# Eight-core Mamba-style scan with a top-2 expert layer: norm two tiles ahead, up weights in quarters, decay rows on ScalarE's queue, output weights cast in DRAM

### Which function is being tuned?

```python
xn = _layernorm(x)
# branch 1: z, xBC, dt = xn @ in_proj_w.T  (4096 + 4352 + 64 columns)
xBC = silu(conv(xBC) + conv_b)              # causal, 4 taps
dt = clip(softplus(dt + dt_bias), 0, 100)
# scan over tokens in chunks, 64 heads of 64, state 128:
Y_diag = einsum('bcln,bcsn,bhcls,bcshp->bclhp', Cc, Bc, exp(segsum(Ac)), Xc)
Y_off = einsum('bcln,bchpn,bhcl->bclhp', Cc, prev_states, exp(A_cum))
y = Y_diag + Y_off + x * D
y = norm_w * (y * rsqrt(mean(y * y) + EPS)) * silu(z)
attn = y @ out_proj_w.T
# branch 2: 8 experts, the best 2 per token
logits = tanh(xt @ Wg1.T) @ Wg2.T           # top 2, softmax of the two
h = silu(einsum('td,ehd->teh', xt, Wup) + bup)
down = einsum('teh,eoh->teo', h, Wdown) + bdown
ffn = einsum('te,teo->to', scores, down)
return x + attn + ffn
```

### Which lines change?

In stage 1 the statistics, the scale and the cast of a tile are issued one tile earlier than before, and SyncE's order of loads and stores follows. In stage 2 each up-weight half becomes two quarters with a semaphore and a gather each; a quarter is gathered again once its matmuls are done, and the matmuls wait for one quarter at a time. The decay rows of stage 3 are issued by ScalarE behind its exponential. The wait for stage 2's x stores goes from the end of that stage to the start of stage 3. In steps 40 to 111 of the scan 24 DMAs copy output blocks 1 to 3 from float32 to a bf16 tensor in DRAM; stage 4 loads from there on ScalarE's queue. At step 117 the first tile of stage 4's inputs (`ygc0`, `ya0`, `yb0`) is loaded into the space of a z-weight buffer.

```diff
-        self.wup_h = [self.din(f"wup{h}", [EXP * 128, WROW // 2]) for h in range(2)]
+        self.wup_h = [self.din(f"wup{q}", [EXP * 128, WROW // 4]) for q in range(4)]
         self.wdn_h = [self.din(f"wdn{q}", [EXP * 128, WROW // 4]) for q in range(4)]
...
+        self.wob_h = self.dint("wob", [3, 128, 32 * 512], BF16)
...
+        self.late = self.sb("late", [128, KT * 512], BF16, mid, side="right")
+        self.ygc0 = self.late[:, 0:I4]
+        self.ya0, self.yb0 = [self.late[:, I4 + b * D:I4 + (b + 1) * D] for b in range(2)]
         self.phase3()
...
+    def gather_rows(self, e, last, t, ya, yb):
+        b = t % 2
+        for y, sem, c in ((ya, self.s_ya[b], t), (yb, self.s_yb[b], NTT + t)):
+            e.indirect_dma_start(y, None, self.ys_h,
+                                 bass.IndirectOffsetOnAxis(self.sli[:, c:c + 1], 0),
+                                 bounds_check=last, oob_is_err=False).then_inc(sem, 16)
...
+            def store_z(t):
+                for j in range(2):
+                    n = 2 * t + j
+                    e.wait_ge(s_z, n + 1)
+                    e.dma_start(self.zs_h[t * 128:(t + 1) * 128, j * 512:(j + 1) * 512],
+                                z16[n % 4][:, :]).then_inc(s_zst[n % 4], 16)
+
+            for t in range(NTT):
                 if t + 3 < NTT:
                     e.wait_ge(s_ap, t + 1)
                     e.dma_start(xt[t % 3][:, :], self.x_h[(t + 3) * 128:(t + 4) * 128, :]
                                 ).then_inc(s_x[t % 3], 16)
-                if t >= 1:
-                    for j in range(2):
-                        n = 2 * (t - 1) + j
-                        e.wait_ge(s_z, n + 1)
-                        e.dma_start(self.zs_h[(t - 1) * 128:t * 128, j * 512:(j + 1) * 512],
-                                    z16[n % 4][:, :]).then_inc(s_zst[n % 4], 16)
+                e.wait_ge(s_hi, t + 1)
+                e.dma_start(self.xnr_h[t * 128:(t + 1) * 128, :],
+                            hi[t % 2][:, :]).then_inc(s_hst[t % 2], 16)
+                if t >= 2:
+                    store_z(t - 2)
+            store_z(NTT - 2)
+            store_z(NTT - 1)
...
+            def cast_hi(t):
+                b = t % 2
+                e.wait_ge(s_ap, t + 1)
+                if t >= 2:
+                    e.wait_ge(s_thi, 2 * (t - 1))
+                    e.wait_ge(s_hst[b], 16 * (t // 2))
+                e.tensor_copy(hi[b][:, :], xnf[b][:, :]).then_inc(s_hi, 1)
+
+            def sub_lo(t):
+                b = t % 2
+                e.wait_ge(s_hi, t + 1)
+                if t >= 2:
+                    e.wait_ge(s_tlo, 2 * (t - 1))
+                e.tensor_tensor(lo[b][:, :], xnf[b][:, :], hi[b][:, :],
+                                ALU.subtract).then_inc(s_lo, 1)
+
+            def evict_hi(t):
+                for j in range(2):
+                    e.wait_ge(s_thi, 2 * t + j + 1)
+                    e.tensor_copy(self.xnT[:, 8 * j:8 * j + 8, t * 128:(t + 1) * 128],
+                                  pb[j][:, :].bitcast(BF16).rearrange("p (k c) -> p k c", k=8)
+                                  ).then_inc(s_evh, 1)
+
             e.memset(epsc[:, :], EPS_LN).then_inc(s_prep, 1)
             stats(0)
+            nb(0)
+            stats(1)
+            cast_hi(0)
+            nb(1)
             e.wait_ge(s_c, 32)
             e.tensor_copy(wsmv[:, :, 64:72], wg1v).then_inc(s_prep, 1)
             e.wait_ge(s_prep, 2)
             e.tensor_tensor(wsmv[:, :, 72:80], wg1v, wsmv[:, :, 64:72],
                             ALU.subtract).then_inc(s_prep, 1)
-            nb(0)
             for t in range(NTT):
-                b = t % 2
+                sub_lo(t)
+                if t + 2 < NTT:
+                    stats(t + 2)
+                evict_hi(t)
+                if t + 2 < NTT:
+                    nb(t + 2)
                 if t + 1 < NTT:
-                    stats(t + 1)
-                e.wait_ge(s_ap, t + 1)
-                if t >= 2:
-                    e.wait_ge(s_thi, 2 * (t - 1))
-                    e.wait_ge(s_hst[b], 16 * (t // 2))
-                e.tensor_copy(hi[b][:, :], xnf[b][:, :]).then_inc(s_hi, 1)
-                if t + 1 < NTT:
-                    nb(t + 1)
-                e.wait_ge(s_hi, t + 1)
-                if t >= 2:
-                    e.wait_ge(s_tlo, 2 * (t - 1))
-                e.tensor_tensor(lo[b][:, :], xnf[b][:, :], hi[b][:, :],
-                                ALU.subtract).then_inc(s_lo, 1)
-                for j in range(2):
-                    e.wait_ge(s_thi, 2 * t + j + 1)
-                    e.tensor_copy(self.xnT[:, 8 * j:8 * j + 8, t * 128:(t + 1) * 128],
-                                  pb[j][:, :].bitcast(BF16).rearrange("p (k c) -> p k c", k=8)
-                                  ).then_inc(s_evh, 1)
+                    cast_hi(t + 1)
                 if t >= 1:
                     small(t - 1)
             small(NTT - 1)
...
-            lnexp(0)
-            apply(0)
+            for t in range(2):
+                lnexp(t)
+                apply(t)
             for t in range(NTT):
-                if t + 1 < NTT:
-                    lnexp(t + 1)
-                    apply(t + 1)
+                if t + 2 < NTT:
+                    lnexp(t + 2)
+                    apply(t + 2)
...
-            for b in range(2):
-                e.wait_ge(s_xst[b], 16 * 32)
...
-            def up_weights(h, c):
-                e.indirect_dma_start(wbuf[h][:, :], None, self.wup_h[h],
+            def up_weights(q, c):
+                e.indirect_dma_start(self.w_piece(q), None, self.wup_h[q],
                                      bass.IndirectOffsetOnAxis(self.wi[:, c:c + 1], 0),
                                      bounds_check=row, oob_is_err=False
-                                     ).then_inc(self.s_wl[h], 16)
+                                     ).then_inc(self.s_wl[q], 16)
...
-                    up_weights(0, 0)
-                    up_weights(1, 0)
+                    for q in range(4):
+                        up_weights(q, 0)
...
                 for u in ups(n):
                     b, h = divmod(u, 2)
-                    if u >= 1:
-                        c, g = divmod(u - 1, 2)
-                        if c + 1 < NBLK:
-                            e.wait_ge(s_um, u)
-                            up_weights(g, c + 1)
                     if h == 0 and b + 2 < NBLK:
                         rows(b + 2)
+                    if b + 1 < NBLK:
+                        e.wait_ge(s_uk, u + 1)
+                        up_weights(2 * h, b + 1)
+                        e.wait_ge(s_um, u + 1)
+                        up_weights(2 * h + 1, b + 1)
...
-                for k in range(KT):
-                    m = e.matmul(bank[:, :], xT[b % 2][:, k * 128:(k + 1) * 128],
-                                 wbuf[h][:, k * 512:(k + 1) * 512],
-                                 start=False, stop=(k == KT - 1))
-                m.then_inc(s_um, 1)
+                for kh in range(2):
+                    e.wait_ge(self.s_wl[2 * h + kh], 16 * (b + 1))
+                    for k in range(8 * kh, 8 * kh + 8):
+                        m = e.matmul(bank[:, :], xT[b % 2][:, k * 128:(k + 1) * 128],
+                                     wbuf[h][:, k * 512:(k + 1) * 512],
+                                     start=False, stop=(k == KT - 1))
+                    m.then_inc(s_um if kh == 1 else s_uk, 1)
...
+        LATE = 7 * NCH + 5
...
-            def load_decay(k):
-                e.wait_ge(s_dm, k - 2)
-                self.load_dl(e, k)
-                self.load_dr(e, k)
...
+            for b in range(2):
+                e.wait_ge(self.s_xst[b], 16 * 32)
...
-                if k + 3 < NI:
-                    load_decay(k + 3)
...
+                if k == D1:
+                    store_rows(NDU - 1)
                 if k >= 2:
                     store_y(k - 2)
-            store_rows(NDU - 1)
+                if k == LATE:
+                    e.wait_ge(s_zm, 5 * NCH)
+                    for b in range(3):
+                        e.wait_ge(s_ygst[b], 16 * len(range(b, 7 * NCH + 1, 3)))
+                    e.dma_start(self.ygc0, self.ygt_h[0]).then_inc(self.s_ygc[0], 16)
...
+            for b in range(2):
+                e.wait_ge(self.s_xst[b], 16 * 32)
...
+                if 40 <= k < 112 and k % 3 == 0:
+                    n = (k - 40) // 3
+                    o, q = divmod(n, 8)
+                    cols = slice(q * 2048, (q + 1) * 2048)
+                    e.dma_start(self.wob_h[o, :, cols], self.wo_h[1 + o, :, cols]
+                                ).then_inc(self.s_wob[o], 16)
+                if k == LATE:
+                    e.wait_ge(s_zm, 5 * NCH)
+                    for b in range(4):
+                        e.wait_ge(s_ys[b], 16 * (NDU // 4))
+                    self.gather_rows(e, slot, 0, self.ya0, self.yb0)
...
+                if k == 1:
```

(135 more changed lines are left out.)

### What did one profiled run look like?

The page is one execution under the profiler, slowest core; times in us unless marked ns, Lnnn a source line. Parts: engine busy times, 40 slices in busy tenths (PEclk is TensorE's granted clock), DMA queues, the critical chain, the costliest instruction groups (busy, mean ns, idle before and its releaser), DMA issues. The chain is left out here.

```text
span 2862.0 us, 43401 instructions; the slowest of 8 cores (2800.7 to 2862.0 us)
## 1 busy us (share of the span) xinstructions
PE 2478.8 (87%) x13892; PEld 1173.6 (41%) x13892; DVE 1273.2 (44%) x1962; ACT 1065.3 (37%) x1826; POOL 341.5 (12%) x367
## 2 busy tenths in 40 slices
PE   4677889798999988986889999898998843999999
PEld 2444444344444444442334444343443421444443
DVE  3443553343333233236675565455665721333331
ACT  3444333333433333334665555454554510000000
POOL 0000011111121111111221111111110010000000
PEclk9778999999999999996899999899999976999998
DMA  9331252666364365246675365554725177444431
GB/s 203 108 114 71 52 122 67 137 121 136 86 139 105 94 127 116 83 106 149 162 178 129 79 152 105 112 106 110 147 82 104 36 199 148 168 156 136 159 121 41
DMA packets 172913, 340.88 MB, mean 119 GB/s; under 512 B 56760, under 2 KB 122552, under 8 KB 156696
## 3 DMA queue, kind: packets, MB, share of 16 engines
q0 software_dynamic: 53344, 156.34, 29.8%
q1 hardware_dynamic: 112824, 180.19, 19.0%
q10 hardware_dynamic: 6528, 1.57, 0.3%
HBM read 880.53 MB, written 96.50 MB: 341 GB/s over the span
## 5 line engine op out<-in xcount | busy, mean ns | idle before, releaser
L871 PE MATMUL psumAll<-xnTb,wx 128*128 128x512 bf16 x2176 | 490.1, 381 | 2.1 <-PEq L452 2.1
L1939 PE MATMUL psumAll<-wo,ygc 128*128 128x512 bf16 x1536 | 344.7, 387 | 46.0 <-DVE acc L1900 46.0
L1487 PE MATMUL psumAll<-wzs,xnTb 128*128 128x512 bf16 x1536 | 349.0, 380 | 12.5 <-DVE early L1690 12.5
L871 PEld LDWEIGHTS psumAll<-xnTb,wx 128*128 128x128 bf16 x2176 | 211.7, 98 | 250.0 <-issue 8.3
L1534 PE MATMUL psumAll<-wbuf,early 128*128 128x512 bf16 x1248 | 306.1, 390 | 9.1 <-DMA wbuf<-wdn,wi 9.1
L853 PE MATMUL psumAll<-wbuf,upbuf 128*128 128x512 bf16 x1248 | 303.0, 399 | 0.0
L1016 DVE SCALAR_TENSOR_TENSOR cacc<-psumAll,convw_s,cacc 128x1023 f32<-128x1023 f32 (+2 forms) x204 | 260.7, 1278 | 11.1 <-DVE cacc L1016 0.5
L1939 PEld LDWEIGHTS psumAll<-wo,ygc 128*128 128x128 bf16 x1536 | 151.4, 99 | 238.0 <-issue 83.6
L1443 POOL DMA_INDIRECT wbuf<-wdn,wi x152 | 155.4, 1022 | 707.1 <-PE psumAll L1534 687.7
L1487 PEld LDWEIGHTS psumAll<-wzs,xnTb 128*128 128x128 bf16 x1536 | 144.3, 98 | 173.6 <-issue 16.0
L1690 DVE SCALAR_TENSOR_TENSOR early<-early,psumAll 128x512 bf16<-128x512 f32 x96 | 66.0, 688 | 282.1 <-ACT early L1580 262.2
(11 more groups left out here) (224 smaller groups left out, 2841.8 us busy)
## 6 DMA issues: line engine op xcount, KB each, us to landing
ys<-yst SPq DMA_DIRECT2D x156, 128.0 KB
wx<-wx POOLq DMA_DIRECT2D x34, 512.0 KB
xt<-x SPq DMA_DIRECT2D x16, 1024.0 KB, 7.5
xg<-xgst SPq DMA_DIRECT2D x64, 256.0 KB
early<-xg SPq DMA_DIRECT2D x32, 512.0 KB
ygt<-ygs SPq DMA_DIRECT2D x128, 128.0 KB
ygc<-ygt SPq DMA_DIRECT2D x16, 1024.0 KB, 8.4
acc<-x SPq DMA_DIRECT2D x16, 1024.0 KB, 6.7
```

The costliest lines, as they stand in the source:

```text
L871: m = e.matmul(pb[conv_bank(n, b2)][:, :], wx[j % 3][:, k * 128:(k + 1) * 128], self.xnT[:, k, t0:t0 + 512], start=(k == 0), stop=(k == KT ...
L1487: m = e.matmul(pb[0][:, :], self.xnT[:, j, c * CH:(c + 1) * CH], wz[fs % 2][:, j * 512:(j + 1) * 512], start=(j == 0), stop=(j == KT - 1))
L1939: m = e.matmul(pb[n % 4][:, :], ygc[t % 3][:, j * 128:(j + 1) * 128], wo_block(s, j), start=(j == 0), stop=(j == 31))
```

### How long did it take before?

| | before |
|---|---|
| median of 3 runs | 2842.08 us (2838.41 to 2863.81) |
| profiled execution, its time | 2863.81 us |
| its span on the slowest core (core 1) | 2862.0 us |
| the 8 cores of it | 2800.7 to 2862.0 us |
| TensorE busy | 2478.8 us, 87% |
| VectorE, ScalarE, GpSimd busy | 44%, 37%, 12% |
| bytes moved by DMA | 340.88 MB, mean 119 GB/s |
| one tile of the norm stage (150.00 to 167.04 us) | 17.04 us |
| busy in 150 to 200 us: TensorE, VectorE, ScalarE | 36.34, 23.21, 24.73 us |
| granted clock in 150 to 200 us | 0.80 |
| TensorE busy in 2350 to 2400 us | 17.98 us, DMA share 1.04 |

### What was predicted before the run?

TensorE was taken to bound the kernel, busy 2479 of 2862 us, with gains from idle time and half-clock stretches; 75 + 27 + 20 + 52 + 5 = 179 us, from 2842 to about 2663 us, range 2605 to 2730.

### Faster or slower?

The edit saved 6.2% of the run time.

The changed kernel takes 2674.43 us (median of 3 runs, 2660.18 to 2679.66), and the kernel before 2842.08 us (median of 3, 2838.41 to 2863.81): 168 us less. The ratio is 0.938, with a 95% interval of 0.929 to 0.947. Some runs were in a slower state, in which the cores of one die or both show a lower granted clock, and the times and ratios here leave them out (with the one such run of each kernel the medians are 2677.05 and 2852.94 us).

The account below looks back on a forecast made before the run.

Parts of the forecast that it names:

- norm: Norm stage: with the norm two tiles ahead, 6.4 us less for each of some 13 steady tiles, counted as 75 us.
- up weights: Projection and up stage: loading quarters once half a group has read them saves about half of 54.0 us waits, 27 us.
- scan: Scan stage: decay rows taken from behind the stores by ScalarE's queue, with bursts and 24 casts remaining: 20 us net.
- output stage: Output stage: first tile loaded during the scan, weights needing no conversion, 52 us; plus 5 us for groups at half clock.
- strongest case against the forecast: Scan: DRAM casts crowd decay rows, 8 us more at each of 24 casts, about 2855 us; slower by over 1%: 0.03.

### Why the time fell as far as forecast, though the terms were off

The prediction summed four gains: norm 75 us, up weights 27, scan 20, output stage 57, together 179 us, and so 2663 us with 2605 to 2730 as the range. The medians fell by 168 us, from 2842 to 2674 us. Measured by stage, in one profile of each kernel, the gains are 98, 60, 3 and 34 us, together 195 us; the profiled run before was 22 us over its median. The whole came out close because two terms were too small and two too large, and that is luck: of the four, only the norm term had its whole mechanism right.

**The main cause is the norm stage, 98 of 195 us.** With the norm one tile ahead, TensorE waited 4.55 us per tile for the bf16 cast, and the z group behind that wait took 5.53 us where the next took 3.62. The granted clock was 0.50 from 159.12 to 164.00 us, behind that wait, and 1.00 in the next z group. With two tiles ahead it is busy for 50.00 of 50 us at a granted clock of 1.00, before 36.34 of 50 us at 0.80. A tile takes 9.66 us and took 17.04. With only this order put back, the stage took 295.5 us instead of 199.7, with 36.35 us busy and a clock of 0.80, and the kernel 2761 us instead of 2674. The mechanism was as the prediction had it: idle time, and half-clock matmuls behind it. The size was not. The prediction put a tile at about 10.7 us, which is what the durations of a tile's rows add up to (10.64 us after the change). On the timeline the rows overlap: a transposition group starts at 102.95 us and lasts 1.05, and the z group starts at 103.84. The start-to-start time is 9.66 us, and 13 tiles x 7.38 us = 96 us. (Its own product, 13 x 6.3 us, is 82 us and not 80, and it counted 75.) Of the 7.38 us, 4.66 were idle, and 2.72 the longer matmul groups (5.53 against 3.62 us, and 1.86 against 1.05 us). The Trainium skill, "TensorE: Matmul & The Clock Gate" (section "What's actually happening"), says that the array's clock is halved by default and that activity releases it. The trace agrees: a group of 16 matmuls took 5.53 us behind an idle 4.55 us, begun at a granted clock of 0.50, and 3.62 us at 1.00 without one.

**Up weights: the step that failed is the reason of the gain.** The prediction gave 27 us, for smaller pieces. The stage gained 60 us, and the wait for these gathers fell from 65 to 8 us. Most of it is when a gather is issued. In the old order GpSimd issued the gather for a half one up group later, behind its wait for the projection weights; in one instance the half's matmuls ended at 621.4 us and its gather was issued at 630.2 us. Two kernels split the cause. With quarters in the old order the stage was 44 us longer. With halves issued at once it was 10 us longer. So the time of issue is worth some 44 to 50 us and the size 10 to 16 us, by which of the two is put in first. The diff showed the moved wait, and the prediction read only the split. The wait for stage 2's x stores, moved to the scan in the same change, was not tested by itself; TensorE's wait at the start of the scan, where it would show, went only from 11.6 to 10.6 us. The Trainium skill, "DMA: Bandwidth & Descriptors" (section "Anatomy of one DMA — SWDGE (gpsimd) path"), says that DMA engines do not wait on semaphores, and that any wait happens on the issuing sequencer before dispatch. The trace agrees: with quarters in the old order GpSimd sat idle for 18.16 us before a load of projection weights, and the gathers behind it in its program went 8.8 us after their matmuls had ended.

**Scan: where 20 us net were counted, a gain and a cost nearly cancel.** The prediction took 58 us of waits for decay rows on core 1 (46 us in the mean of the cores), less an allowance for the bursts and the casts. The scan went from 991 to 988 us, a gain within the spread of the profiles (981 to 995 us for the same scan code). Without the casts the changed kernel's scan takes 972 us, 19 us less than before. So the casts cost some 16 us, a cost that the "20 us net" did not price by itself. Of the 19 us, 6 are the shorter wait before the output stage's first matmul, which falls in the scan as the stages are cut. The larger loss is that a wait of 46 us for decay rows was worth far less than 46 us. It fell to 9 us, but TensorE's waits for ScalarE's down eviction rose from 1 to 23 us and for VectorE's gate from 12.5 to 29 us, so its idle time in the scan went only from 86 to 81 us. With the decay rows put back on SyncE's queue the decay waits rose by 56 us, the other two fell by 38 us, and the scan was 13.5 us longer (6 to 20 us against all like scans). The kernel before shows the two waits side by side, at one new expert (core 1; `SPq` is SyncE issuing a DMA).

```profile
1931.14 9.65 SPq L205 DMA_DIRECT2D early<-csA  x1
...
1948.01 0.60 ACT L1608 ACTIVATE yst<-psumAll 128x512 bf16<-128x512 f32 x1 [12.92 <-DMA ys<-yst]
...
1949.05 1.01 PE L1471 MATMUL psumAll<-early 27*128 27x512 bf16 x2 [12.09 <-DMA early<-csA]
```

SyncE's issue of decay rows takes 9.65 us. ScalarE waits 12.92 us for a store of down rows to free its buffer, and is released 1 us before TensorE gets its decay rows. After the change the same kind of moment looks like this (core 1):

```profile
1768.28 0.60 ACT L1660 ACTIVATE yst<-psumAll 128x512 bf16<-128x512 f32 x1 [12.09 <-DMA ys<-yst]
...
1769.02 3.19 PE L1586 MATMUL psumAll<-wbuf,early 128*128 128x512 bf16 x8 [8.23 <-ACT yst L1660]
```

The decay rows are there, and TensorE waits for ScalarE, which still waits for the store.

**Output stage: the first tile ahead and bf16 weights gave 34 us where 57 were counted.** Of the 57 us, some 6 fall in the scan stage by the way the stages are cut. The prediction read the wait of 46.0 us as one for converted weights. Its row names VectorE's `acc`, and the timeline of the kernel before says what VectorE waited for (core 1).

```profile
2357.17 1.03 POOL L1857 DMA_INDIRECT ya<-ys,sli  x1 [44.58 <-DVE acc L1892]
...
2361.58 7.08 PE L1939 MATMUL psumAll<-wo,ygc 128*128 128x512 bf16 x32
...
2409.04 2.35 DVE L1888 SCALAR_TENSOR_TENSOR acc<-ya,wts,acc 128x2048 f32<-128x2048 bf16 x1 [42.94 <-DMA ya<-ys,sli]
...
2414.66 9.72 PE L1939 MATMUL psumAll<-wo,ygc 128*128 128x512 bf16 x38 [46.00 <-DVE acc L1900]
```

TensorE has its first converted block and uses it at 2361.58 us. Then it waits for a bank that VectorE empties only after it has added the expert rows of the third tile. Their gather, behind the converted weights on GpSimd, landed 51.7 us after its issue, at 2408.88 us, and the last block of weights at 2407.58 us. Without the casts in DRAM, but with the first tile loaded early, that wait is still there (46.4 us on core 1) and the stage takes 537 us; with the casts it takes 506 us. So the casts carry this gain almost alone. The three converted blocks took 94 to 102 us from the first issue to the last landing (over the cores, before), the three bf16 blocks 47 to 54 us. The casts also move these loads from GpSimd, where the gathers of rows stood behind them, to ScalarE; no run separates that from the smaller bytes. What was missed is that 12 MB of bf16 weights, issued first on ScalarE's queue, crowd all that TensorE needs before them: it waited 27.9 us on core 1 for the small load of the scores. With the weights held back until the scores had landed, that wait was gone, but 27.3 us of waits for other loads took its place and the stage was 5.5 us shorter. That the bytes of the first 70 us bound this stretch more than their order is what this suggests; it was not tested by taking bytes away.

The strongest case against the forecast, 8 us more at each of the 24 casts (192 us), did not come: all casts together cost the scan some 16 us.

### What carries over to other kernels?

When a diff splits a load, look first at when each piece is issued, and at what the issuing engine waits for ahead of it; here that was worth three to four times the split itself. A wait that ends in a burst of transfers is worth only what is left when the next wait of the same burst is ended too: read the other engines' waits in the same microseconds before counting it. Where a wait is put down to an engine, look at what that engine waited for: here 46 us behind VectorE were a late gather of rows. Where TensorE idles a few us in every tile, count the half-clock matmuls behind each gap as well, and take the tile's floor from start to start, not from the sum of durations.

### What did the runs show of the hardware?

- A single DMA issue on SyncE took 9.65 us during a burst of weight gathers (core 1 before), where the next two issues of decay rows took 0.42 and 0.40 us. SyncE's issue can stall while ScalarE's does not. On core 1 of the changed kernel SyncE's store of `ygt` was in issue from 1747.26 us for 8.57 us, and inside that time ScalarE issued decay rows in 0.30 and 0.41 us:

```profile
1747.26 8.57 SPq L1423 DMA_DIRECT2D ygt<-ygs  x1
...
1751.52 0.30 ACTq L208 DMA_DIRECT2D early<-csB  x1
...
1751.84 0.41 ACTq L214 DMA_DIRECT2D early<-csA  x1
```

  The Trainium skill, "DMA: Bandwidth & Descriptors" (section "Issuing engines are not separate DMA queues"), says that issuing from several engines saves only the sequencer's time, usually small beside the DMA. Here that time was 8.57 us against 0.30, so the measurement differs in such a burst.
- A cast of 512 KB (bf16) from DRAM to DRAM landed 8.0 us after its issue (median of 24, core 1 after), and 24 of them beside the scan raised the DMA share there from 0.53, in the changed kernel without them, to 0.61 (mean of the cores).
- The start of the output stage moved 304 GB/s at a DMA share of 0.84 with bf16 weights (2119 to 2190 us, core 1 after), and 209 GB/s at 0.95 where the loads converted from float32 (2311 to 2415 us, core 1 before).
